# A layer of selected neurons by rows instead of by columns, and its token sums inside the attention stage

## What was changed

The second layer becomes `RowLayer`. A step's window of turned slots is the stationary operand and the neuron's weights, held in SBUF for all 128 neurons, are the moving one, so that the product has the slots on its partitions. Each of the 225 products is copied out whole and stored by SyncE in batches of four steps to `rk_parts`, laid out as 128 x 225 rows; nothing is scattered. `SlotOrder` of this layer also works out, for each token and choice, the row of `rk_parts` in which the result lies (`row_of`). Weights are loaded in five shares by ScalarE's queue: neurons 84 to 127 once the first layer's products are through, neurons 0 to 83 (96 KB each) once the hidden rows are stored, since their place is in use until then.

`combine_restored` and `sparse_attention` become one block, `restored_attention`. GpSimd gathers each tile's four rows by `row_of` (100 indirect DMAs, two tiles in flight), VectorE adds them and normalises in groups of five tiles, and TensorE and ScalarE turn and project q and k, all between the tiles of the attention by a fixed schedule. To free two PSUM banks for that, the attention's scores rotate over three banks instead of four and its values use one instead of two.

In the front, the patch weights are loaded by SyncE's queue ahead of the patches, the embeddings are normalised before the first tile instead of among the tiles, and the group weights are spread by ScalarE instead of GpSimd.

```diff
 class SlotOrder:                                   # rows is m.row_of for the second layer, None for the first
...
+            then(masked)
+            then(dve.tensor_tensor(self.first[:, :], incl[:, 0:1], need[:, 0:1], ALU.subtract))
+            then(dve.scalar_tensor_tensor(off[:, :], self.first[:, :], float(P), off[:, :], ALU.mult, ALU.subtract))
+            masked = dve.scalar_tensor_tensor(chosen[:, 0:TOKENS], chosen[:, 0:TOKENS], off[:, :], cum[:, 0:TOKENS], ALU.mult,
+                                              ALU.add)
...
+                if self.rows is not None:
+                    dve.max(self.row8[:, j, :], m.bank[self.BANKS[j]][:, P:2 * P])
                 dve.max(self.z8[:, j, :], m.bank[self.BANKS[j]][:, 0:P]).then_inc(self.zmax, 1)
...
+        if self.rows is not None:
+            pe.transpose(bank[:, P:2 * P], m.chosen[self.r][:, now], m.ident[:, :])

+def tiles_before(s):
+    return min(SLOT_TILES, -(-(SLOTS // NEURONS * s + P) // P))
+
+class RowLayer:
+    BATCH, OUT_RING, IN_RING = 4, 3, 4
+    BANKS = 6
...
+        held = -(-5 * PADDED // D)
+        self.shares = [(held, NEURONS)] + [(lo, min(held, lo + held // 4)) for lo in range(0, held, held // 4)]
...
+    def gather(self, pool):
+        for t in range(SLOT_TILES):
+            if t >= X_RING:
+                pool.wait_ge(self.turned, t - X_RING + 1)
+            pool.indirect_dma_start(out=self.x[:, t % X_RING, :], out_offset=None, in_=self.rows,
+                                    in_offset=bass.IndirectOffsetOnAxis(ap=self.m.source[:, self.r, t:t + 1], axis=0))\
+                .then_inc(self.gathered[t % X_RING], 16)
+    def turn(self, pe, t):
+        pe.wait_ge(self.gathered[t % X_RING], 16 * (t // X_RING + 1))
+        if t >= 2:
+            pe.wait_ge(self.xt_out, t - 1)
+        pe.transpose(m.bank[t % 2][:, 0:P], self.x[:, t % X_RING, :], m.ident[:, :]).then_inc(self.turned, 1)
+    def lift(self, act, t):
+        act.wait_ge(self.turned, t + 1)
+        act.activation(self.slots[:, t * P:(t + 1) * P], self.m.bank[t % 2][:, 0:P], ACT.Copy).then_inc(self.xt_out, 1)
+    def steps_after(self, t):
+        return [s for s in range(STEPS) if tiles_before(s) == t]
+    def take_windows(self, dve):
+        for s in range(STEPS):
...
+            dve.wait_ge(self.xt_out, tiles_before(s))
+            if s >= self.IN_RING:
+                dve.wait_ge(self.o_ready, s - self.IN_RING + 1)
+            dve.tensor_copy(self.window[:, s % self.IN_RING, :], self.slots[:, bass.ds(begins[s % LOADS], P)])\
+                .then_inc(self.windows_out, 1)
+    def product(self, pe, s):
...
+        if s == 0:
+            pe.wait_ge(self.w_ready, 16 * len(self.shares))
+        pe.wait_ge(self.windows_out, s + 1)
+        if s >= self.BANKS:
+            pe.wait_ge(self.o_out, s - self.BANKS + 1)
+        pe.matmul(m.bank[2 + s % self.BANKS][:, 0:D], self.window[:, s % self.IN_RING, :],
+                  self.w[:, bass.ds(self.owners[s % LOADS], 1), :].rearrange("q t n -> q (t n)"), start=True, stop=True)\
+            .then_inc(self.o_ready, 1)
+    def take(self, act, s):
+        b, i = divmod(s, self.BATCH)
+        act.wait_ge(self.o_ready, s + 1)
+        if i == 0 and b >= self.OUT_RING:
+            act.wait_ge(self.stored[b % self.OUT_RING], 16 * (b // self.OUT_RING))
+        act.activation(self.o[:, b % self.OUT_RING, i, :], self.m.bank[2 + s % self.BANKS][:, 0:D], ACT.Copy).then_inc(self.o_out, 1)
+    def store(self, sp):
...
+            sp.dma_start(self.parts[:, s0:s1, :], self.o[:, b % self.OUT_RING, 0:s1 - s0, :])\
+                .then_inc(self.stored[b % self.OUT_RING], 16)

 def neuron_layers(nc, p, m, a):
...
-                for t in range(SLOT_TILES):            # TensorE
-                    restore.turn(pe, t)
-                    if t:
-                        restore.products(pe, t - 1, t)
-                restore.drain(pe, SLOT_TILES - 1)
+                for t in range(SLOT_TILES + 1):
+                    if t < SLOT_TILES:
+                        restore.turn(pe, t)
+                    for s in restore.steps_after(t):
+                        restore.product(pe, s)
...
+                act.wait_ge(windows.o_ready, STEPS)    # ScalarE
+                restore.load_weights(act, 0)
+                act.wait_ge(sums.stored, 16 * TURNS)
+                for share in range(1, len(restore.shares)):
+                    restore.load_weights(act, share)
+                for t in range(SLOT_TILES + 2):
+                    if t < SLOT_TILES:
+                        restore.lift(act, t)
+                    for s in restore.steps_after(t - 1):
+                        restore.take(act, s)

+def restored_attention(nc, p, m, a):
...
+    sums = {-1: [0, 1, 2, 3, 4, 5, 6], 0: [7, 8, 9], 1: [10], 2: [11], 3: [12], 4: [13], 5: [14], 6: [15], 7: [16, 17],
+            8: [18, 19], 9: [20], 10: [21], 11: [22], 12: [23], 13: [24]}
+    norms = {-1: 0, 1: 1, 6: 2, 9: 3, 14: 4}
+    turns = {0: 0, 2: 1, 7: 2, 10: 3, 15: 4}
+    chunks = {0: [0], 2: [1], 3: [2], 8: [3], 11: [4], 12: [5], 16: [6], 17: [7]}
...
+                for u in sums[-1][0:GROUP]:            # GpSimd; gather(u) issues four indirect DMAs
+                    restored.gather(pool, u)
+                restored.rstd(pool, 0)
+                for u in sums[-1][GROUP:]:
+                    restored.gather(pool, u)
+                attend.clear(pool)
+                for i in new[0]:
+                    attend.block(pool, i, restored.qk.out)
+                for t in range(TILES + 1):
+                    if t + 1 < TILES:
+                        for i in new[t + 1]:
+                            attend.block(pool, i, restored.qk.out)
+                    if t:
+                        attend.keep(pool, t - 1)
+                    if t < TILES:
+                        attend.lower(pool, t)
+                    if t in norms:
+                        restored.rstd(pool, norms[t])
+                    for u in sums.get(t, ()):
+                        restored.gather(pool, u)
+                    if t:
+                        attend.scale(pool, t - 1)
...
+                tokens(-1)                             # VectorE; tokens(t): the sums and norms of slot t
+                for t in range(TILES):
+                    attend.select(dve, t)
+                    tokens(t)
```

More of the change, by code:

```diff
@@ L387, in _ @@
             dve.wait_ge(bias_ready, 1)
+            emb.take(dve)
+            dve.wait_ge(s["c_tok"], 48)
             for c in range(PCH):
@@ L440, in _ @@
                 if g == 0:
[L441 to L445, removed]
+                    qk.scale_bias(pool)
         @block.scalar
@@ L495, in _ @@
             pe.wait_ge(s["c_ident"], 3)
+            emb.turn(pe)
             turn(0)
@@ L506, in _ @@
                     project(slot)
[L507 to L511, removed]
                 for c, o in pieces[slot][1:]:
@@ L590, in clear_gaps, with product @@
         gaps = self.m.q1[:, :, QSTRIDE - SEQ:].rearrange("q h (i k) -> q h i k", k=QSTRIDE)[:, :, :, SEQ:QSTRIDE]
[L591 to L598, removed]
+        return eng.memset(gaps, 0.0)
+    def product(self, pe, c, o, bank):
         m = self.m
-        if g == 0:
+        if c == 0 and o == 0:
             pe.wait_ge(*self.loaded)
[L602 to L610, removed]
@@ L612, in take @@
-    def take(self, act, g):
-        m = self.m
[L614 to L625, removed]
+        for h in range(2):
+            mm = pe.matmul(bank[0:DH, 0:self.N], self.w[:, h, o * DH:(o + 1) * DH],
+                           m.xt[:, h, c * self.N:(c + 1) * self.N], start=(h == 0), stop=(h == 1))
@@ new lines, in product, with take @@
+        mm.then_inc(self.ready, 1)
+    def take(self, act, c, o, bank):
+        m = self.m
+        at = QSTRIDE - SEQ + c * self.PER * QSTRIDE
+        act.wait_ge(self.ready, 4 * c + o + 1)
+        if o < 2:
+            out = m.q1[:, o, at:at + self.PER * QSTRIDE].rearrange("q (i k) -> q i k", k=QSTRIDE)[:, :, 0:SEQ]
+            got = bank[0:DH, 0:self.N].rearrange("q (i k) -> q i k", k=SEQ)
+        else:
+            out, got = m.k1[:, o - 2, c * self.N:(c + 1) * self.N], bank[0:DH, 0:self.N]
+        act.activation(out, got, ACT.Identity, bias=self.bias[:, o:o + 1]).then_inc(self.out, 1)
@@ L1182, with __init__ @@
     BANKS = (2, 3, 4, 5, 6)
-    def __init__(self, p, m, r, area, sb):
-        self.m, self.r = m, r
+    def __init__(self, p, m, r, area, sb, rows=None):
+        self.m, self.r, self.rows = m, r, rows
         (self.cleared, self.counted, self.step, self.incl_ready, self.masked, self.turned, self.zmax, self.split,
@@ L1199, in __init__ @@
         self.z8 = sb(f"z8{r}", [P, GROUP, 8])
+        if rows is not None:
+            self.row8 = sb(f"row8{r}", [P, GROUP, 8])
+            self.place_of = area(TILES * 4).rearrange("q (t k) -> q t k", k=4)
+            self.step_of = area(TILES * 4).rearrange("q (t k) -> q t k", k=4)
```

(106 more changed lines are left out.)

302 lines of the change are left out of this document (159 added, 143 removed).

## The computation

```python
w_fk, _ = topk_sparsify(softmax(logits_fk), 4)     # 4 of 128 neurons for each token, with weights
w_rk, _ = topk_sparsify(softmax(logits_rk), 4)
h   = sum over n of w_fk[n] * (x @ f_know[n])      # first layer:  192 -> 128
out = sum over n of w_rk[n] * (h @ r_know[n])      # second layer: 128 -> 192
x   = x + out                                      # then layer norm, and 12-head attention of the second block:
q, k, v = split(layernorm(x) @ qkv_w.T + qkv_b)
scores  = q @ k.T * scale / temp                   # per image and head: 49 x 49
scores  = where(scores >= 24th largest of the row, scores, -inf)
out     = softmax(scores) @ v
```

## Baseline

| | before |
|---|---|
| median of 3 runs | 1789.43 us (1786.28 to 1794.09) |
| profiled execution | 1775.96 us, span 1774.2 us |
| mean granted TensorE clock in it | 0.769 of full speed |
| TensorE (PE) matmul busy | 1182.8 us (67%) |
| VectorE (DVE) busy | 965.1 us (54%) |
| GpSimd (POOL) busy | 700.3 us (39%) |
| ScalarE (ACT) busy | 411.5 us (23%) |

### Profiler output for the unedited kernel

How to read it: one execution, slowest core, us unless ns; L and a number is a source line. 1 busy time by engine, 2 the same in 40 slices (tenths; PEclk the granted TensorE clock), 3 DMA queues, 4 the chain that set the end, 5 groups by cost and what they waited for, 6 DMA issues and landing times. The chain is left out here.

```text
span 1774.2 us, 29599 instructions
## 1 busy us (share of the span) xinstructions
PE 1182.8 (67%) x8244; PEld 909.9 (51%) x8244; DVE 965.1 (54%) x4652; ACT 411.5 (23%) x1163; POOL 700.3 (39%) x757
## 2 busy tenths in 40 slices
PE   5798985536467878416777726777787683069990
PEld 5774773335267778415567623334444472036660
DVE  4753555889585333263334449299999756301114
ACT  1233213400122222102222202333333311012220
POOL 1212030000665477527767731267767520410005
PEclk9898987557587987758778867877767675579995
DMA  8002001000223655555446544000000000143314
GB/s 279 2 1 72 2 1 56 0 1 1 70 72 106 177 171 166 166 177 136 132 135 192 178 143 135 1 2 2 2 2 2 2 1 0 40 137 110 98 35 119
DMA packets 119475, 138.45 MB, mean 78 GB/s; under 512 B 19204, under 2 KB 99972, under 8 KB 119332
## 3 DMA queue, kind: packets, MB, share of 16 engines
q1 hardware_dynamic: 97540, 93.00, 17.9%
q0 software_dynamic: 18976, 40.20, 7.4%
q10 hardware_dynamic: 2816, 3.51, 0.6%
HBM read 105.34 MB, written 31.31 MB: 77 GB/s over the span
## 5 line engine op out<-in xcount | busy, mean ns | idle before, releaser
L1395 POOL DMA_INDIRECT ring<-xn_rows,source x98 | 103.2, 1053 | 228.1 <-DVE source L1268 175.0
L1434 PE MATMUL bank<-tail,ring 128*96 x900 | 161.8, 318 | 45.1 <-issue 43.9
L1468 DVE COPY arena<-bank 96x256 f32 x225 | 94.8, 421 | 156.0 <-PE bank L1434 137.8
L1434 PE MATMUL bank<-arena,ring 96*128 x900 | 143.6, 310 | 35.0 <-issue 32.0
L1434 PEld LDWEIGHTS bank<-tail,ring 128*96 128x96 f32 x900 | 129.1, 194 | 52.5 <-issue 48.9
L1434 PEld LDWEIGHTS bank<-arena,ring 96*128 96x128 f32 x900 | 134.0, 224 | 38.4 <-issue 38.3
L1882 DVE MAX8 tail<-tail 128x8 f32<-128x49 f32 x900 | 106.7, 193 | 43.0 <-ACT tail L1944 42.8
L1415 PE MATMUL bank<-ident,ring 128*96 128x128 f32 (+1 forms) x294 | 75.3, 330 | 81.1 <-DMA ring<-hidden_rows,source 66.6
L1468 DVE COPY tail<-bank 128x128 f32 x225 | 65.6, 292 | 115.2 <-PE bank L1434 105.5
L1395 POOL DMA_INDIRECT ring<-hidden_rows,source x98 | 92.5, 944 | 69.4 <-DMA hidden_rows<-arena 39.8
L1403 POOL DMA_INDIRECT fk_parts<-ring,target x98 | 95.0, 969 | 46.5 <-ACT ring L1487 26.9
(11 more groups left out here) (285 smaller groups left out, 2539.2 us busy)
## 6 DMA issues: line engine op xcount, KB each, us to landing
ring<-L_ffn_f_know SPq DMA_DIRECT2D x225, 96.0 KB
ring<-L_ffn_r_know SPq DMA_DIRECT2D x225, 96.0 KB
ring<-rk_parts SPq DMA_DIRECT2D x24, 384.0 KB, 3.7
arena<-L_ffn_w SPq DMA_DIRECT2D x16, 576.0 KB, 4.3
arena<-x SPq DMA_DIRECT2D x4, 1920.0 KB, 17.2
moe_in<-zeros SPq DMA_DIRECT2D x1, 3072.0 KB, 12.0
arena<-moe_in SPq DMA_DIRECT2D x8, 384.0 KB, 4.7
moe_out<-arena POOLq DMA_DIRECT2D x8, 384.0 KB, 5.1
```

Of the source, the lines that this page charges most:

```text
L1395: pool.indirect_dma_start(out=self.x[:, t % X_RING, :], out_offset=None, in_=self.rows, in_offset=bass.IndirectOffsetOnAxis(ap=self.m.sour ...
L1434: mm = pe.matmul(m.bank[2 + s % 4][0:self.op, o * WINDOW:(o + 1) * WINDOW], self.w[:, s % W_RING, h, o * self.op:(o + 1) * self.op], self. ...
L1468: dve.tensor_copy(self.product_of[:, :, bass.ds(begins[s % LOADS], WINDOW)], m.bank[2 + s % 4][0:self.op, 0:self.oh * WINDOW].rearrange("q ...
```

## Forecast, written ahead of the run

TensorE was to limit the second layer and VectorE the merged combining and attention. From 1789 us, -70 (second layer) - 7 (merged stage) + 8 (slot order) - 2 (front) = -71 gave 1718 us, range 1672 to 1764.

## Measured

Run time went up by 1.9%.

| | before | after |
|---|---|---|
| median | 1787.86 us (4 runs, 1783.16 to 1794.09) | 1824.64 us (4 runs, 1811.10 to 1829.98) |
| ratio after/before | | 1.0192, 95% interval 1.0127 to 1.0257 |
| profiled execution | 1775.96 us | 1829.98 us |
| span of it, mean granted clock | 1774.2 us, 0.769 | 1828.2 us, 0.739 |

The change made the kernel 1.9% slower, by 37 us in the medians; the two profiled executions lie 54 us apart. Executions of one kernel with the new parts scatter by up to 37 us. Stage lengths are therefore read within each trace.

A forecast was written before the change was run, and what follows sets the result against it.

The forecast's parts named there:

- The second layer: Second layer of neurons, first gather of hidden rows to end: TensorE the limit, 190 us in place of 261, some 70 less.
- the merged stage: Combining and attention in one block: VectorE sets the length, 355 us in place of 363, 5 to 10 less.
- 305 us of VectorE work: Combining and attention in one block: what VectorE owes, about 305 us, before adding a start and a drain.
- a start and a drain: Ends of combining and attention: some 40 us for 28 gathers, turns and projections before the first selection, 10 us after.
- the lost scatters: Second layer: 98 scatters of about 1.25 us each leave GpSimd's queue, which with the gathers set the layer's length.
- the combining's VectorE time: VectorE work that combining brings into the block shared with attention: 46.1 and 16.0 us in its two stretches.
- The strongest way to the other side: 100 gathers make GpSimd the pace, combining and attention take 450 us, second layer 230, kernel about 1850; slower: chance 0.05.
- The products: Second layer, TensorE: 225 products of 192 columns at 0.54 us each, 121 us.
- the wait for the weights: Start of the second layer: the first product waits for 8.3 MB of weights, 28 us and a landing, about 32.
- the front and first attention: Start of the kernel, where the prediction named only the front: 2 us less.
- the second slot order's added work: Ahead of the first layer's products: more VectorE work in the second slot order, 8 us more.

## Looking back

### Why the prediction was wrong

The prediction was 1718 us, faster; measured was 1824.64, slower. The step that failed is the merged stage: combining and attention in one block were to take 355 us in place of 363, as 305 us of VectorE work, in which VectorE waits for nothing, and 50 us for a start and a drain. They took 455.1. VectorE worked 340.3 us and stood still for 114.8. Between the profiles the forecast was a change of -71 us and the measured one +54; of these 125 us, 99 lie in this stage and 25 in the second layer. "The loop" is here the part of the stage from the mask of the first tile to that of the last: 379.2 us, 245.7 before.

1. **The main cause: GpSimd's 125 us of indirect DMAs were moved, not removed, to a place where VectorE waits for them.** The old second layer scattered its rows to the tokens' order, 98 DMAs at 1.28 us; the new one leaves them and has each token gather four, 100 DMAs at 1.25 us. GpSimd's busy time is 699.6 us, before 700.3. I credited the layer with the lost scatters and priced the gathers only in the merged stage's start. In GpSimd's in-order queue a tile's gathers stand in the turn of the loop in which VectorE adds its rows, and VectorE waited 30.8 us in the loop for rows to land. With the same bytes loaded by SyncE from fixed rows instead, the merged stage fell from 455.1 to 408.6 us, half of the 91.7 by which it had grown, and these waits to 2.8. With combining and attention in blocks of their own, all else as changed, the two stages took 425.3 us against 363.4 before the change, and the kernel 1790.46 us, level with the old one: outside the merge too, the gathers eat what the row layer brings, and the merge costs another 30 us on top of that.
2. **Projections made just in time.** A tile's keys wait for the q and k projection that TensorE makes in the same turn of the loop; four waits of up to 13 us on GpSimd, 39.2 us in all, and VectorE stands still behind them, 24.6 us in the loop for kept probabilities. With q and k loaded beforehand from other data these waits of VectorE were gone and the loop fell from 379.2 to 343.7 us. The gains overlap: with rows by SyncE as well it was 331.1. TensorE's mean granted clock was 0.68 in this loop and 0.73 in the old one; no run shows how much of the waiting for projections that makes.
3. **VectorE's work costs more beside GpSimd's.** I added the combining's VectorE time as it had been measured alone. Four additions took 1.78 us alone and up to 4.3 us between the attention's tiles; all 100 took 66.2 us, 39.9 before. Where neither gathers nor projections held the loop up, moving them to a place where GpSimd has no tensor operation under way brought them back to a median of 419 ns from 717 and took 21 us off the loop, from 331.1 to 310.0. In the kernel as changed the same move gained 13 us of the loop and tells nothing of this cause, for there GpSimd still worked under some of the moved additions: those of the loop took 50.0 us after the move, 53.6 before it. The 310.0 us are 64 more than the 245.7 of the old loop: 30 for the additions of 18 tiles, 24 for VectorE's other added work, mostly normalising, and some 11 of waits that no run separated.
   The Trainium skill, page "SBUF — State Buffer", section "Who interferes with whom", says that a VectorE instruction with two SBUF inputs contends with a GpSimd instruction that reads SBUF, and that one with at most one SBUF input does not, outside the 2-port performance modes. This trace agrees for the additions, stretched from 419 to 1980 ns at the most, and for `max`, which kept 194 ns against 193 before. The normalising, whose one input tensor in SBUF comes with two scalars for each row, was stretched as well: a median of 732 ns in the merged stage, 374 with the two kinds of work in blocks of their own. Whether it runs in such a mode no run shows.
4. **The strongest way to the other side** in the prediction was a merged stage of 450 us because 100 gathers make GpSimd the pace, within a chance of 0.05 for slower. The length came true (455.1), but its mechanism only in part, so that the agreement is partly luck: GpSimd was busy 291 us of the 455 and did not set the pace, and without its gathers the stage still took 408.6. What the sum lacked was not room on GpSimd, busy 29 to 39 of 50 us in the slow part, but the waits that the order of its queue brings to VectorE.
5. **The second layer: the mechanism was right, a term was missing.** Predicted were 190 us, measured 220.6, before 265.5. The products (0.55 us each) and the wait for the weights (the first product 29 us after the first gather; forecast 32) came as forecast. Missing was that VectorE stands still for about 4 us at a load of 15 window beginnings into registers, 50.9 us in 13 waits, now in the path of every product. With fixed addresses, so that neither VectorE nor TensorE loads a register, the layer took 183.5 us.
6. **The smaller terms.** The stages before the second layer: 6 us less for the front and first attention (forecast 2), 13 more from there with the second slot order's added work (forecast 8). The first is not resolved, since the same code took from 251.9 to 269.2 us there in the profiles of the experiments (275.2 before); the second part took 510.3 to 521.4 us in them, 2 to 13 more than the 508.6 before.

### What to carry to other kernels

A step that is taken out of one stage has to be looked for in the next: compare an engine's busy time over the whole program, here 700.3 against 699.6 us, before crediting its loss. When two stages are merged, look not at the busy shares alone but at what each engine will wait for in the in-order queues: rows and projections that were made in the turn that used them stretched the turns, and the loop was shorter where they were there beforehand; how short a lead would do, no run tried. And additions of two SBUF operands belong where GpSimd has no tensor operation under way; whether a new place is such a one has to be read from the trace, as the total of their busy time (62.4 to 30.1 us in one kernel here, 53.6 to 50.0 in another).

### What the runs showed of the hardware

- A VectorE addition of two SBUF operands (128x192, fp32) took 419 ns alone, also beside a running series of indirect DMAs issued by GpSimd (maximum 420 ns over 100 additions in the block that only combines), and up to 1980 ns beside GpSimd's tensor operations; in the kernel with the sums alone moved four of them took up to 7.55 us. The normalising (`tensor_scalar`, 128x192, fp32, one tensor input) took a median of 374 ns in that block and 732 in the merged stage.
- Loading 15 window beginnings from SBUF into VectorE's registers cost about 4 us (3.99 us at 905.5 us of the trace), some 0.27 us a register. Before the change the same loads fed copies behind the products and hardly showed: 0.4 us of idle time put down to issue in all 450 copies of both layers.
